# The order of the key blocks in the second pass of a fused attention kernel

## What was changed

The list of steps of the second pass keeps the first half of the queries as it was (key blocks 0 to 3). For the second half, the four full blocks 0 to 3 and the four blocks on the diagonal 4 to 7 alternate; the widths of its eight steps go from 512, 512, 512, 512, 512, 384, 256, 128 to 512, 512, 512, 384, 512, 256, 512, 128. DEAL, TURN_MAX and the numbers of cuts that are waited for are worked out from PASS2, so they follow the new order.

```diff
-            PASS2 = [(c, j) for c in range(CHUNKS) for j in range(4 * (c + 1))]
+            PASS2 = [(0, j) for j in range(4)] + [(1, j) for half in range(4) for j in (half, half + 4)]
```

## The program it belongs to

```
scores = einsum('bhqd,bhkd->bhqk', Q, K) * scale        # + c_q - c_k in the second attention
scores = where(tril(ones((s, s))), scores, -inf)
attn   = softmax(scores, axis=-1)
out    = einsum('bhqk,bhkd->bhqd', attn, V)              # s = 1024
# heads: 16 of 16 (first), 32 of 8 (second), 16 of 16 (third)
```

## Where the time went without the edit

| | |
|---|---|
| median of 3 runs | 2037.86 us (2036.68 to 2045.26) |
| profiled execution, its own time | 2040.47 us |
| its span in the trace | 2038.7 us, mean granted TensorE clock 0.928 |
| TensorE busy | 1752.5 us, 86% of the span |
| VectorE busy | 1377.5 us, 68% |
| ScalarE busy | 1052.1 us, 52% |
| GpSimd busy | 263.2 us, 13% |
| second-pass exponentials, first attention, first batch row | from 195.8 us |

### Its profile

How to read it: one execution, slowest core, us unless ns; L and a number is a source line. 1 busy time by engine, 2 the same in 40 slices (tenths; PEclk the granted TensorE clock), 3 DMA queues, 4 the chain that set the end, 5 groups by cost and what they waited for, 6 DMA issues and landing times. The chain is left out here.

```text
span 2038.7 us, 33175 instructions
## 1 busy us (share of the span) xinstructions
PE 1752.5 (86%) x12188; PEld 962.5 (47%) x12196; DVE 1377.5 (68%) x2953; ACT 1052.1 (52%) x1843; POOL 263.2 (13%) x393
## 2 busy tenths in 40 slices
PE   7777998989998898987776898988999899898777
PEld 5543436634333663436562343753443376343646
DVE  5847845378895538838775783538888464883876
ACT  5343673426667442666353366443666744366534
POOL 0311120000000000224142022000000000022414
PEclk9868999979999997998887899997999999799888
DMA  7017201221100118000012710122110012600010
GB/s 227 16 55 137 31 2 44 52 84 40 28 16 2 44 49 140 2 2 1 1 50 73 126 16 2 44 64 80 39 29 9 2 44 77 113 2 1 1 26 27
DMA packets 60669, 91.59 MB, mean 45 GB/s; under 512 B 12724, under 2 KB 46564, under 8 KB 59748
## 3 DMA queue, kind: packets, MB, share of 16 engines
q1 hardware_dynamic: 60504, 89.42, 18.5%
HBM read 65.04 MB, written 23.56 MB: 43 GB/s over the span
## 5 line engine op out<-in xcount | busy, mean ns | idle before, releaser
L1540 DVE TENSOR_REDUCE mx<-ps 128x1 f32<-128x512 f32 (+4 forms) x1248 | 731.8, 643 | 136.8 <-PE ps L1314 111.8
L1518 ACT ACTIVATE probs<-ps 128x1024 f32<-128x1024 f32 (+3 forms) x640 | 492.5, 823 | 360.9 <-PE ps L1335 260.8
L1308 PE MATMUL ps<-arena_k,arena_q 61*128 61x512 bf16 (+7 forms) x1536 | 420.0, 348 | 25.6 <-DVE mx L1540 17.0
L1335 PE MATMUL ps<-arena_q,arena_k 99*128 99x512 bf16 (+7 forms) x1536 | 346.6, 333 | 26.9 <-ACT probs L1518 9.4
L1308 PEld LDWEIGHTS ps<-arena_k,arena_q 96*128 96x128 bf16 (+1 forms) x1536 | 127.5, 99 | 322.9 <-DVE mx L1540 232.3
L1368 PE MATMUL ps<-probs,v_aug 128*9 128x512 f32 (+7 forms) x2560 | 272.4, 499 | 1.6 <-ACT u_sb L1506 1.3
L1314 PE MATMUL ps<-masks 64*128 64x128 bf16 (+5 forms) x1120 | 191.0, 240 | 0.0
L1335 PEld LDWEIGHTS ps<-arena_q,arena_k 99*128 99x128 bf16 (+1 forms) x1536 | 115.8, 96 | 138.9 <-ACT probs L1518 61.8
L675 ACT ACTIVATE sd<-var 128x1 f32<-128x1 f32 x144 | 29.2, 203 | 231.1 <-DVE var L628 231.1
L1229 POOL TENSOR_SCALAR_AFFINE_SELECT probs<-probs 128x256 f32<-128x256 f32 x160 | 65.1, 412 | 454.3 <-ACT probs L1518 453.0
L1580 DVE RECIPROCAL rec<-ps 128x16 f32<-128x16 f32 x64 | 16.1, 251 | 156.9 <-PE ps L1377 156.9
(11 more groups left out here) (190 smaller groups left out, 2985.3 us busy)
## 6 DMA issues: line engine op xcount, KB each, us to landing
parts_scratch<-arena_q SPq DMA_DIRECT2D x30, 384.0 KB, 4.1
arena_q<-parts_scratch SPq DMA_DIRECT2D x72, 128.0 KB, 8.1
wL_lo<-wlo_scratch SPq DMA_DIRECT2D x4, 2144.0 KB, 7.9
parts_scratch<-attn_tok SPq DMA_DIRECT2D x12, 384.0 KB, 3.0
arena_k<-parts_scratch SPq DMA_DIRECT2D x12, 384.0 KB, 7.2
wA<-in_wA SPq DMA_DIRECT2D x3, 1024.0 KB, 7.8
arena_q<-parts_scratch SPq DMA_DIRECT2D x48, 64.0 KB, 2.8
arena_k<-parts_scratch SPq DMA_DIRECT2D x12, 256.0 KB, 9.0
```

Source lines behind the costliest of these rows:

```text
L1308: mm = pe.matmul(bank[:, h, :], aug_q[r0:r0 + rows1, s, t // 4, slot + h, t % 4 * P:(t % 4 + 1) * P], aug_k[r0:r0 + rows1, s, half, slot + ...
L1335: return pe.matmul(ps[:, bank + a, 0:N], aug_k[r0:r0 + rows2, s, j // 4, slot, j % 4 * P:(j % 4 + 1) * P], aug_q[r0:r0 + rows2, s, c, slot ...
L1518: act.activation(prob(i)[:, :, 0:N], ps[:, b:b + 2, 0:N], ACT.Exp, scale=scale).then_inc(exp_done, 1)
L1540: dve.tensor_reduce(mx[:, g % 2, half, t, h0:h0 + per], ps[:, bank, 0:per * n].rearrange("p (h n) -> p h n", h=per), AX, ALU.max).then_inc ...
```

## Expected

It took TensorE to set the pace, with no arithmetic added or removed. 18 us of new waiting less about 11 us of relief left 7 us more: 2045 us, between 2025 and 2062.

## Measured

The kernel needs nearly the same time, 0.45% more.

The changed kernel takes 2049.81 us (median of 18 runs, 2042.27 to 2056.96), the kernel before 2041.95 us in 18 runs beside it: ratio 1.0045, 95% interval 1.0035 to 1.0054. The span of the profiled run grew from 2038.7 to 2047.7 us, 9.0 us. TensorE and VectorE got no more work: TensorE is busy for 1750.2 us (1752.5 before), VectorE for 1374.6 (1377.5). The difference is waiting.

The account below looks back on a forecast made before the run.

Parts of the forecast that it names:

- The step that named the chain and its cover: Between groups: a later last pass-1 block leaves TensorE 0.6 us (first, third attention) or 0.8 us (second) less cover.
- The sum of new waiting: At the hand-overs between groups: 12 x 0.6 + 14 x 0.8 = 18 us of new TensorE waiting.
- The relief: Moved TensorE work fills bank waits (17.0 us in all) and VectorE starts the chain sooner: about 11 us back.
- TensorE sets the pace: Where the change acts: TensorE's matmuls run almost without gaps in a 28.4 us group of the second attention.
- The strongest case for faster: Moved work fills every bank wait, half the 45.8 us for maxima goes: about 2010 us; faster by over 0.5%, chance 0.2.
- the 17.3 us that were read as waits for the placement: Over the program before the change: 17.3 us of placement waits, taken as a sign the chain is already uncovered.

## Looking back

### Why the prediction was right

The forecast was 2045 us (2025 to 2062) with the likeliest case slightly slower, by 7 us; measured were 2049.81 against 2041.95 us, a ratio of 1.0045, about 9 us. Most of the distance from 2045 is the base: the forecast added its 7 us to 2037.86, and the kernel before took 2041.95 beside the changed one.

**Main cause.** Between two groups lies a serial chain: VectorE reduces and splits the row maxima, TensorE transposes them, VectorE copies, a DMA places them, and only then can the next group's scores start. The new order puts the last pass-1 block, which starts the chain, half a step later and leaves less work of TensorE behind it. TensorE's gaps for the split maxima grew from 45.8 to 53.6 us and for the placement from 7.5 to 11.5. With the old order and only the later deal of the new one the kernel took 2058.99 us (ratio 1.0081); with the new order, the blocks due at 75% instead of 83% and the transpose five places behind the last block instead of three, it took 2027.39 us (0.9925). So the hand-over is what costs in the changed kernel, 11.8 us of gaps. The order is not free by itself, though: with the new order and the old deal, where TensorE has no gap for the placement, the kernel took 2058.87 us (1.0067), mainly because the exponentials of a wide step held up the narrow step behind it, 21.9 us of waits in place of 9.4. What an order costs hangs on the deal that goes with it.

**The step that named the chain and its cover** was right, in direction and place. It said that less work of TensorE would be left behind the last block, 0.6 us less in each of 12 hand-overs of the first and third attention and 0.8 us less in each of 14 of the second. In the second attention the cover before the transpose shrank by 0.70 us and, counting only the waits that the view names, the one after it by 0.10, together the 0.8 that was forecast. In the first it shrank by 0.44 us before the transpose and by 0.14 behind it (4.24 us less a bank wait of 0.35 became 4.12 us less a wait of 0.37), near the 0.6.

**The sum of new waiting, 18 us, was too large**: 11.8 were measured (7.8 and 4.0). In the first and third attention 12 x 0.6 = 7.2 us were forecast and 8.2 came. The mis-sized term is that of the second attention, 14 x 0.8 = 11.2 us, where 3.6 came. The cover shrank as forecast, but the waits of a hand-over grew only by 0.36 and 0.10 us, because VectorE finished the last block 0.34 us sooner after its start (3.65 to 3.31 us from block to transpose); and before the last group of that attention the wait for the maxima fell, from 1.71 to 1.53 us in the first batch row. The prediction had that effect, but as part of a relief of 11 us taken off at the end.

**The relief** was smaller where it was looked for: the waits for banks fell from 17.0 to 12.3 us, 4.7, all of it in the first and third attention, where at eight hand-overs a wait of 0.35 us for a bank behind the transpose only gave way to one for the placement. The 11 us had not been worked out from rows. And 3.5 us were not foreseen: waits for exponentials rose from 9.4 to 12.9 us, all in the last group of each attention; that a narrow step now follows a wide one there is read from the timeline. New waiting was put 6 us too high and the relief 6 us too high as well, so that the sum of 7 us came close is luck; the sign, and the chain as the place of the cost, came from the mechanism.

**"TensorE sets the pace"** was only half of it. VectorE is busy for 25.1 of the 28.4 us of a group, TensorE for 26.6. With room for the chain in the old order (blocks due at 75%, the transpose five places behind) the waits for the maxima fell from 45.8 to 31.0 us and the time stayed (0.9992, 0.9977 to 1.0007): the waits that VectorE's reductions end rose by 14.4 us, those of pass-1 blocks for banks among them from 17.0 to 22.2, since VectorE frees none while it works the chain.

**The strongest case for faster**, that the moved work fills the bank waits and the maxima come early enough, did not happen at this deal. Something like it did once the chain had room: bank waits of 9.4 us, waits for the maxima of 28.6 and a group of the second attention of 27.70 us. The new order then beats the old one with the same room by 0.69 us a group; that the unmasked wide step behind the last block gives TensorE work that needs no bank is a reading of the two timelines, not tested apart. The price set on this case, about 2010 us, is not the sum of its terms: 2037.86 less 17.0 and half of 45.8 is 1998. Nor could half of the 45.8 us go by what happens between groups: six waits before the first group of each attention, about 26 us, stayed above 4 us each in every kernel, and about 20 are left. Likewise the 17.3 us that were read as waits for the placement are those of weight loads, which run beside matmuls; TensorE's own gaps for it were 7.5 us. Neither reading entered the sum of 18 us.

### What to carry to other kernels

When a schedule is dealt by a share of the work, a new order of steps also moves the points at which serial chains start; work out what lies behind the last producer before and after. Test order and deal apart and together: here the same order cost 0.45% with the deal that followed it, 0.67% with the old one, and the kernel gained 0.75% with room for the chain, of which the room alone, in the old order, shows 0.08%, within noise. A gap on the fuller engine that goes away may be no gain while the engine it waited for is nearly as full; look for the name under which it comes back.

### What the runs showed of the hardware

A placement of 24 KB in the second attention took longer than I had expected: from the end of the copy (529.53 plus 0.21) to the first scores that need it (532.83) the changed kernel spends 3.09 us, for two transfers of 12 KB issued one behind the other. In the first attention, where it is one transfer of 24 KB, the same distance is 2.85 us (from 254.31 plus 0.21 to 257.37). The Trainium skill's page "SBUF — State Buffer", section "The DMA setup-cost knee", says that a transfer pays about 2 us whatever its size. The trace is in line with a large fixed part, and no run here varied the bytes of a placement. On VectorE, a chain of seven operations of 0.18 to 0.19 us each took 1.47 us (527.47 to the end of the last at 528.94), more than two of the reductions beside it (four in 2.48 us), for operands of 16 to 32 elements a partition.
